# Self attention of a decoder layer: scores from 32-row products of parts instead of 96-row products of stacks

### Which function is being tuned?

```python
q = _split(lora_linear(x, Wq, bq, Bq, Aq))
k = _split(lora_linear(x, Wk, bk, Bk, Ak))
v = _split(lora_linear(x, Wv, bv, Bv, Av))
scores = jnp.einsum('bhqd,bhkd->bhqk', q, k) * SCALE
attn = jax.nn.softmax(scores, axis=-1)
out = jnp.einsum('bhqk,bhkd->bhqd', attn, v)
...
x = _layernorm(x + _L0_attn_ref(x, ...), axis=-1)
x = _layernorm(x + _L0_xattn_ref(x, ctx_2048, ...), axis=-1)
x = _layernorm(x + _L0_ffn_ref(x, ...), axis=-1)
```

### Which lines change?

The stacks and all transfers into them are gone. The high and low parts of all four units stay in memory, in rows of the projection's own order (the host no longer permutes the columns of the q and k weights), and are operands themselves: each score is the sum of three products over 32 rows, written for two heads at a time whose rows are neighbouring groups of 32 partitions. The shift is no row of a stack but a fourth product over one row, of ones with the negated maxima. To have them in the row that belongs to each head, the transpose is replaced by eight products whose stationary operand is one column of maxima broadcast to 32. Maxima and exponentials of two heads come in one slot, every second slot; both heads' banks must be free before the pair starts. The slots are closer together: the first maxima move from slot 7 to 5, the exponentials follow them after 5 slots instead of 6 or 8, the values after 4 instead of 5, and the main part of the cross attention starts at slot 37 instead of 42. The weights' loads no longer wait for the fourth stack, only for the last weight's split.

```diff
-SELF_MAX_AT, SELF_EXP_AFTER, SELF_BIAS_AT = 7, (6, 8), 5
+SELF_MAX_AT, SELF_EXP_AFTER, SELF_BIAS_AT = 5, 5, 5
+SELF_CONSTANTS = 6
+PAIR = 2
...
-    fourth = [mem("weights").sb("sa_qst3", [P, SG, COLS], F32R), Region(nc, r.at, r.end).sb("sa_kst3", [P, SG, COLS], F32R)]
+    mrow = Region(nc, r.at, r.end).sb("sa_mrow", [P, 2, L], F32R)
...
-    part = {n: r.sb(f"sa_part_{n}", [P, COLS], F32R) for n in ["qh", "ql", "kh", "kl"]}
-    third, first, second = [[r.sb(f"sa_{m}st{n}", [P, SG, COLS], F32R) for m in "qk"] for n in (2, 0, 1)]
-    qst, kst = [[stacks[m] for stacks in (first, second, third, fourth)] for m in (0, 1)]
+    part = {}
+    for u in (2, 3, 0, 1):
+        for n in "qk":
+            part[n, u] = [r.sb(f"sa_{n}{m}{u}", [P, COLS], F32R) for m in "hl"]
...
-    mrow = r.sb("sa_mrow", [SG * CC, 2, P], F32R)
+    one = r.sb("sa_one", [P, 1], F32R)
...
-    STACK_AT = {n: PART_AT[n] for n in "qk"}
     MAX_AT = [SELF_MAX_AT + SG * i for i in range(ITEMS)]
-    TURN_AT = [slot + SG for slot in MAX_AT]
-    EXP_AT = [slot + SELF_EXP_AFTER[i // SG] for i, slot in enumerate(MAX_AT)]
-    VALUES_AT = [slot + SG + 1 for slot in EXP_AT]
+    TURN_AT = [slot + SG - 1 for slot in MAX_AT]
+    EXP_AT = [slot + SELF_EXP_AFTER for slot in MAX_AT]
+    VALUES_AT = [slot + SG for slot in EXP_AT]
...
-    STACKED = (96, 96, 96, 112)
+    TERMS = (0, 0), (1, 0), (0, 1)
...
-    m_order = [(MAX_AT[i] + n, 0, (i, n)) for i in range(ITEMS) for n in range(SG)]
+    m_order = [(MAX_AT[i] + n - n % PAIR, 0, (i, n)) for i in range(ITEMS) for n in range(SG)]
...
-        def stack(name, u):
-
-            wait.wait_ge(s_pl, 2 * u + "qk".index(name) + 1)
-            if u == 1:
-                for low in s_llo.values():
-                    wait.wait_ge(low, len(MERGE))
-            elif u == 2:
-                wait.wait_ge(s_merged, DC * len(MERGE))
-            elif u == 3:
-                weights_split(wait, "o")
-                wait.wait_ge(s_xl, DC)
-            dst, parts = (qst, "hlh") if name == "q" else (kst, "hhl")
-            for r in range(3):
-                sp.dma_start(dst[u][r:3 * SDH:3].bitcast(F32),
-                             part[name + parts[r]][:, :].bitcast(F32)).then_inc(s_st[u], 16)
...
-            for i, n in now(slot, EXP_AT, SG):
-                e = SG * i + n
-                wait.wait_ge(s_e, e + 1)
-                wait.wait_ge(s_av, (e - PROBS) // SG + 1)
-                act.activation(prob[:, e % PROBS, :, :], eb[e % 2][:, :], ACT.Exp, scale=S_SCALE).then_inc(s_exp, 1)
-            for i, _ in now(slot - 1, TURN_AT):
-                b, u = divmod(i, SG)
-                wait.wait_ge(s_mfree, m_at[i, "turn"] + 1)
-                for t in range(CC):
-                    act.dma_start(qst[u][96:97, :, b * L + t * P:b * L + (t + 1) * P].bitcast(F32),
-                                  mrow[SG * t:SG * (t + 1), i % 2, :].bitcast(F32)).then_inc(s_row[i % 2], 16)
...
-                    if u:
-                        wait.wait_ge(s_st[u - 1], 96)
-                    act.activation(part[name + "h"][:, :], pj[bank_of[n]][:, :], ACT.Identity,
+                    if u > 1:
+                        wait.wait_ge(s_merged, DC * len(MERGE))
+                    act.activation(part[name, u][0][:, :], pj[bank_of[n]][:, :], ACT.Identity,
...
-            wait.wait_ge(s_copied, SG)
+            wait.wait_ge(s_copied, CC * (b + 1))
...
-            for i, n in now(slot, EXP_AT, SG):
+            for i, n in pairs(slot, EXP_AT):
                 b, u = divmod(i, SG)
                 e = SG * i + n
-                wait.wait_ge(s_row[i % 2], 32 * (i // 2 + 1))
-                wait.wait_ge(s_exp, e - 1)
+                wait.wait_ge(s_mfree, m_at[i, "turn"] + 1)
+                wait.wait_ge(s_exp, e)
                 for t in range(CC):
-                    last = pe.matmul(eb[e % 2][:, t * L:(t + 1) * L],
-                                     kst[u][0:97, n, b * L + t * P:b * L + (t + 1) * P],
-                                     qst[u][0:97, n, b * L:(b + 1) * L], start=True, stop=True)
-                last.then_inc(s_e, 1)
-            for i, n in now(slot, MAX_AT, SG):
+                    keys = slice(b * L + t * P, b * L + (t + 1) * P)
+                    for term, (of_q, of_k) in enumerate(TERMS):
+                        for j in range(PAIR):
+                            pe.matmul(eb[(e + j) % 2][:, t * L:(t + 1) * L], part["k", u][of_k][rows_of(n + j), keys],
+                                      part["q", u][of_q][rows_of(n + j), b * L:(b + 1) * L], start=(term == 0),
+                                      stop=False)
+                    for j in range(PAIR):
+                        row = slice((n + j) * SDH, (n + j) * SDH + 1)
+                        last = pe.matmul(eb[(e + j) % 2][:, t * L:(t + 1) * L], one[row, :].broadcast_to([1, P]),
+                                         mrow[row, i % 2, :], start=False, stop=True)
+                        if t == CC - 1:
+                            last.then_inc(s_e, 1)
+            for i, _ in now(slot, TURN_AT):
+                m = m_at[i, "turn"]
+                wait.wait_ge(s_cst, SELF_CONSTANTS)
+                wait.wait_ge(s_mfree, m)
+                for t in range(CC):
+                    for n in range(SG):
+                        shift = mneg[:, i % 2, SG * t + n:SG * t + n + 1].broadcast_to([P, SDH])
+                        last = pe.matmul(mb[m % 2][rows_of(n), t * P:(t + 1) * P], shift, ident[:, :],
+                                         start=True, stop=True)
+                last.then_inc(s_mb, 1)
+            for i, n in pairs(slot, MAX_AT):
                 b, u = divmod(i, SG)
                 m = m_at[i, n]
-                wait.wait_ge(s_st[u], STACKED[u])
-                wait.wait_ge(s_mfree, m - 1)
+                wait.wait_ge(s_pl, 2 * u + 2)
+                wait.wait_ge(s_ph, 2 * u + 2)
+                wait.wait_ge(s_mfree, m)
                 wait.wait_ge(s_merged, DC * len(MERGE))
                 for t in range(CC):
-                    last = pe.matmul(mb[m % 2][:, t * L:(t + 1) * L],
-                                     qst[u][0:96, n, b * L + t * P:b * L + (t + 1) * P],
-                                     kst[u][0:96, n, b * L:(b + 1) * L], start=True, stop=True)
-                last.then_inc(s_mb, 1)
-            for i, _ in now(slot, TURN_AT):
-                m = m_at[i, "turn"]
-                wait.wait_ge(s_cst, 8)
-                wait.wait_ge(s_mfree, max(m - 1, m_at[i, SG - 1] + 1))
-                pe.transpose(mb[m % 2][0:SG * CC, 0:P], mneg[:, i % 2, :], ident[:, :]).then_inc(s_mb, 1)
+                    queries = slice(b * L + t * P, b * L + (t + 1) * P)
+                    for term, (of_q, of_k) in enumerate(TERMS):
+                        for j in range(PAIR):
+                            last = pe.matmul(mb[(m + j) % 2][:, t * L:(t + 1) * L],
+                                             part["q", u][of_q][rows_of(n + j), queries],
+                                             part["k", u][of_k][rows_of(n + j), b * L:(b + 1) * L],
+                                             start=(term == 0), stop=(term == len(TERMS) - 1))
+                            if t == CC - 1 and term == len(TERMS) - 1:
+                                last.then_inc(s_mb, 1)
...
+            for i, _ in now(slot, TURN_AT):
+                m = m_at[i, "turn"]
+                wait.wait_ge(s_mb, m + 1)
+                wait.wait_ge(s_e, SG * (i - 1))
+                wait.wait_ge(s_xl, DC)
+                dve.tensor_copy(mrow[:, i % 2, :], mb[m % 2][:, 0:L]).then_inc(s_mfree, 1)
...
-            for i, n in now(slot, MAX_AT, SG):
-                m = m_at[i, n]
-                wait.wait_ge(s_mb, m + 1)
-                dve.tensor_reduce(mneg[:, i % 2, n::SG], mb[m % 2][:, :].rearrange("p (t n) -> p t n", t=CC),
-                                  AX.X, ALU.max, negate=True).then_inc(s_mfree, 1)
-            for i, _ in now(slot, TURN_AT):
-                m = m_at[i, "turn"]
-                wait.wait_ge(s_mb, m + 1)
-                wait.wait_ge(s_row[i % 2], 32 * (i // 2))
-                dve.tensor_copy(mrow[:, i % 2, :], mb[m % 2][0:SG * CC, 0:P]).then_inc(s_mfree, 1)
+            for i, first in pairs(slot, MAX_AT):
+                for n in range(first, first + PAIR):
+                    m = m_at[i, n]
+                    wait.wait_ge(s_mb, m + 1)
+                    dve.tensor_reduce(mneg[:, i % 2, n::SG], mb[m % 2][:, :].rearrange("p (t n) -> p t n", t=CC),
+                                      AX.X, ALU.max, negate=True).then_inc(s_mfree, 1)
...
         def stacks(wait, u):
-            wait.wait_ge(s_e, SG * (ITEMS - SG + u + 1))
+
+            wait.wait_ge(s_e, SG * (ITEMS - SG + (2, 4)[u // 2]))
+
+        def last_weight(wait):
+            weights_split(wait, "o")
...
-            left.stacks(wait, 3)
+            left.last_weight(wait)
...
-    def rows_by_group(t, heads):
-
```

(61 more changed lines are left out.)

### Where does the old version spend its time?

One profiled execution on the slowest core, in us unless ns is written; L12 is line 12 of the kernel. 1 busy time (PEld: TensorE's weight loads), 2 busy tenths in 40 slices (PEclk: granted clock), 3 DMA queues, 4 the chain that ended last, 5 costly groups with the idle time before them and its releaser, 6 DMA issues.

```text
span 381.9 us, 4955 instructions; the slowest of 8 cores (366.3 to 381.9 us)
## 1 busy us (share of the span) xinstructions
PE 295.6 (77%) x1668; PEld 177.5 (46%) x1668; DVE 253.7 (66%) x423; ACT 182.6 (48%) x345; POOL 199.5 (52%) x193
## 2 busy tenths in 40 slices
PE   0246995785396888587698799998997988998991
PEld 0124783673254665346344443343342243866650
DVE  1399541451594889498897599879995121895985
ACT  1545431142553636564010589877874689334110
POOL 8456533433196485798600247778722233374572
PEclk9999999696668969689556599999997699999997
DMA  7970987959657435468701663465678530000002
GB/s 169 262 245 1 220 222 171 242 148 222 196 146 176 133 100 172 119 177 147 199 2 48 174 177 114 131 200 174 153 200 223 178 98 0 2 2 0 30 0 82
DMA packets 38120, 52.09 MB, mean 136 GB/s; under 512 B 6945, under 2 KB 20449, under 8 KB 37805
## 3 DMA queue, kind: packets, MB, share of 16 engines
q1 hardware_dynamic: 33263, 42.96, 41.8%
q10 hardware_dynamic: 4832, 8.82, 9.3%
HBM read 31.48 MB, written 7.55 MB: 102 GB/s over the span
## 4 chain that ended last, share of the span: by engine, by line
PE 36%; DVE 21%; DMA 15%; SPq 9%; ACT 6%; issue 5%; POOL 5%; ACTq 1%; POOLq 0%; DVEq 0%
PE bank L1244 6%; PE bank L1199 5%; PE bank L1672 5%; DMA sa_kst<-sa_part_kl 5%; PE bank L1234 4%; PE bank L95 3%; DMA sa_qst<-sa_mrow 3%; PE bank L97 3%; PE bank L96 3%; PE bank L498 2%; DMA sa_lora_raw_a<-lora_a 2%; SPq L317 2%; SPq L950 2%; DVE fw_mag L1487 2%; DMA xa_craw<-c 2%
## 5 line engine op out<-in xcount | busy, mean ns | idle before, releaser
L1303 DVE TENSOR_REDUCE xa_mneg<-bank 128x1 f32<-128x512 f32 x128 | 80.3, 679 | 6.8 <-PE bank L1244 6.5
L1091 ACT ACTIVATE xa_prob<-bank 128x512 f32<-128x512 f32 x128 | 68.4, 603 | 25.1 <-PE bank L1234 24.4
L1474 POOL TENSOR_TENSOR fw_raw<-fw_raw,fw_mag 128x512 f32<-128x512 f32 x40 | 48.0, 1200 | 35.1 <-DVE fw_mag L1487 35.1
L1244 PE MATMUL bank<-xa_kst,xa_qst 63*128 63x512 f32 x128 | 51.6, 511 | 6.1 <-DVE xa_mneg L1303 3.2
L1234 PE MATMUL bank<-xa_qst,xa_kst 64*128 64x512 f32 x128 | 44.5, 510 | 3.3 <-DMA xa_qst<-xa_mrow 2.0
L606 DVE TENSOR_REDUCE sa_mneg<-bank 128x2 f32<-128x512 f32 x32 | 21.7, 682 | 22.9 <-PE bank L545 22.8
L1199 PE MATMUL bank<-xa_prob,xa_v 128*32 128x512 f32 x256 | 36.7, 647 | 0.0
L1234 PEld LDWEIGHTS bank<-xa_qst,xa_kst 64*128 64x128 f32 x128 | 18.4, 200 | 35.7 <-ACT xa_prob L1091 21.4
L415 ACT ACTIVATE sa_prob<-bank 128x512 f32<-128x512 f32 x32 | 19.0, 595 | 32.5 <-PE bank L534 29.6
L1244 PEld LDWEIGHTS bank<-xa_kst,xa_qst 63*128 63x128 f32 x128 | 23.6, 215 | 23.6 <-DVE xa_mneg L1303 16.8
L1608 POOL TENSOR_TENSOR ff_total<-ff_prod,ff_mag 128x512 f32<-128x512 bf16 x16 | 23.4, 1461 | 19.8 <-DVE ff_mag L1701 19.8
(11 more groups left out here) (190 smaller groups left out, 607.4 us busy)
## 6 DMA issues: line engine op xcount, KB each, us to landing
fw_raw<-wg ACTq DMA_DIRECT2D x32, 256.0 KB, 3.9
wg_rounded<-fw_mag SPq DMA_DIRECT2D x32, 128.0 KB, 3.1
ff_wg<-wg_rounded SPq DMA_DIRECT2D x32, 128.0 KB, 3.6
xa_kst<-xa_part_k SPq DMA_DIRECT2D x24, 128.0 KB, 3.7
xa_qst<-xa_part_q SPq DMA_DIRECT2D x24, 128.0 KB, 2.8
sa_qst<-sa_part_qh SPq DMA_DIRECT2D x8, 256.0 KB, 5.0
sa_kst<-sa_part_kh SPq DMA_DIRECT2D x8, 256.0 KB, 5.9
fw_raw<-wo SPq DMA_DIRECT2D x8, 256.0 KB, 3.3
```

Of the source, the lines that this page charges most:

```text
L1091: act.activation(prob[place[e]][:, :], banks[eb[e]][:, :], ACT.Exp, scale=X_SCALE)\
L1244: pe.matmul(banks[mb[m]][:, :], qst[u % 3][rows_of, n // 8, t * P:(t + 1) * P], kst[u % 3][rows_of, n // 8, :], start=True, stop=True).the ...
L1303: dve.tensor_reduce(mneg[:, n // XTURN, column:column + 1], banks[mb[m]][:, :], AX.X, ALU.max, negate=True).then_inc(s_mfree, 1)
L1474: pool.tensor_tensor(raw[:, :], raw[:, :], fmag[i % MADE][:, :], ALU.add).then_inc(s_fs, 1)
```

### How long did it take before?

| | |
|---|---|
| median of 3 runs | 382.96 us (380.74, 382.96, 393.29) |
| the profiled execution | 383.68 us; span of its slowest core 381.9 us |
| spans of the cores | 366.3 to 381.9 us, granted clock 0.870 to 0.893 |
| PE, PEld busy | 295.6 us (77%), 177.5 us (46%) |
| DVE busy | 253.7 us (66%) |
| ACT, POOL busy | 182.6 us (48%), 199.5 us (52%) |
| chain that ended last | PE 36%, DVE 21%, DMA 15%, SPq 9%, ACT 6%, issue 5%, POOL 5% |
| moved by DMA | 52.09 MB |

### What was predicted before the run?

Between 38 and 160 us no engine was taken to bind the kernel, which waits for its own copies. 382.96 less about 30 us of waits plus 14 us of TensorE work gave 367 us, between 355 and 383.

### Did it help?

New time over old: 1.0328, so slower.

The changed kernel took 392.22 us (median of 4 runs, 391.08 to 396.64); the kernel before took 381.85 us (377.92 to 393.29) beside it. The ratio is 1.0328, with a 95% interval of 1.0195 to 1.0462: some 10 us slower, where 16 us less was forecast. Medians here are of all runs, while ratios and intervals leave out those that fell into a slower state, in which a kernel on all cores takes some per cent longer.

A forecast was written before the change was run, and what follows sets the result against it.

The forecast's parts named there:

- The waits of the chain, some 30 us, are what the change takes away.: Between 38 and 160 us: removing stack and row transfers takes at most about 30 us of TensorE idle time, all subtracted.
- The added products cost 14 us, if two heads run side by side.: On TensorE: 0.69 us more per pair of heads, 11 us for 16 pairs, plus perhaps 3 us for the turns.
- Denser work holds the clock nearer to full.: TensorE between 38 and 160 us, granted clock 0.82 before: denser work should hold it nearer to full; no time given.
- A few slots fewer bring the cross attention forward, and nothing gives it back.: From 160 to 300 us: the cross attention simply shifts earlier by what is gained before, with nothing given back or much added.
- The way to the other side that was named,: 32-row products don't overlap: 37 us in all against 30 us of waits removed, about 390 us; slower given 0.09.

### Why was the prediction wrong?

The changed kernel is slower because two costs, TensorE's added products and the closer slots, stand against a gain that was about a fifth of the forecast one. (A slot is one step of the list by which every engine interleaves the phases.) Four kernels show it, as ratios to the kernel before. Without any transfer into a stack, with the slots of before and one product of high parts in place of three: 0.987 (0.979 to 0.996). With all three products: 1.007 (1.000 to 1.014). With the closer slots as well, which is the changed kernel: 1.033 (1.020 to 1.046). With the closer slots and one product: 0.998 (0.994 to 1.002). So from 381.9 us the missing transfers took 6.5 us, the products added 7.9 and the slots 8.9, and that makes the 392.2 us. What turned a result near 1 into a clear loss is the closer slots: first maxima at slot 5 instead of 7, exponentials 5 slots after them instead of 6 and 8, the cross attention's main part from slot 37 instead of 42. The products are as large a cost, but they were in the forecast, at 14 us.

- **"The waits of the chain, some 30 us, are what the change takes away."** This step failed most: 30 us were forecast, and about 6 us came (375.4 us beside 381.9 us, or 1.3%). Even that is rather an upper figure, since the run that shows it has 3.7 us less of score products than the kernel before. The prediction called the 30 us of TensorE's idle time the most that the change can take, and then put all of it into the sum. The price could be seen to be less. The three transfers that it read in the chain of the slowest core lasted 22.95 us together, and TensorE was busy for 17.12 us of that. The shift's transfers alone, taken out of the kernel before, gave 5.4 us (373.6 beside 379.0), although TensorE's waits for them showed 9.9 to 17.3 us in its eight cores. A wait in the chain was taken for time won. That other work of the same slots stood behind each one fits these numbers, but it was not traced wait by wait.
- **"The added products cost 14 us, if two heads run side by side."** The condition held: two 32-row products start every 0.12 us, so a pair's twelve take 0.70 us. The size was near at most. Leaving out two of three terms, 15 us by those rows, gained 13 us with the closer slots (0.998 instead of 1.033) and about 8 us with the old ones (375.4 instead of 383.3 us). The Trainium skill says under "TensorE: Matmul & The Clock Gate", Part 3, that products in different tiles of 32 rows run concurrently in the same array. The trace agrees: 0.12 us for two at once, and 0.115 us for one of 96 rows. The Trainium skill says on the same page, under "Why this matters for your kernels", that one product over 32 rows takes the same time as one over 128. The trace agrees here too: products over 128 rows and 256 columns also start every 0.12 us in the changed kernel.
- **"Denser work holds the clock nearer to full."** Right in the first part. From 42 to 85 us in core 0 TensorE was busy for 43.00 of 43 us at a granted clock of 1.00 (the 2.4 GHz level all the time), against 37.97 us at 0.86 before. From 85 to 185 us the clock stayed where it was, 0.82 against 0.80, a mix of the 2.4 and the 1.2 GHz level. So this help came, and the kernel was slower in spite of it.
- **"A few slots fewer bring the cross attention forward, and nothing gives it back."** This step had the sign wrong. The slots were taken to cost nothing; they cost 9 us (392.2 instead of 383.3 us). The cross attention's first maximum came 8.6 us later than before in core 0 and not sooner. With the old slots ScalarE's longest wait for an exponent's product was 3.7 us and with the closer ones 8.1 us, VectorE's waits for ScalarE in the rounding of weights 4.3 and 14.2 us in total (core 0, 85 to 190 us). From the last self-attention exponential to the first cross-attention maximum it was 27.4 us with the closer slots, 20.8 us with the old ones and 20.8 us before the change (medians of eight cores); with two thirds of the products left out it was still 27.4 us. The likely mechanism is that the slots had carried slack: a late step was made up before anyone stood, and with fewer slots between dependent steps each engine, which works in order, comes to its next instruction before the other's result is there and holds up all behind it. The waits fit this; it was not shown apart from SyncE's queue, which the slots also relieve (below).
- **The way to the other side that was named,** 32-row products that don't overlap and 390 us, had a time near the measured one by accident. They do overlap.

This line is from the kernel before: busy time of the engines in its slowest core, summed over the stretches of the three transfers (7.56, 10.15 and 5.24 us).

```profile
sum 22.95, PE 17.12 PEld 13.21 DVE 3.53 ACT 2.67 POOL 7.97; mean PE 5.71 PEld 4.40 DVE 1.18 ACT 0.89 POOL 2.66
```

These rows show the slots' part: busy time and granted clock in core 0 from 85 to 185 us, first as changed, then with the slots put back.

```profile
85.00:185.00 100.00, 76.30 (x760) 53.94 (x750) 65.53 (x90) 44.16 (x92) 63.58 (x61) 0.82 0.56 152
```

```profile
85.00:185.00 100.00, 81.10 (x738) 57.82 (x738) 70.15 (x97) 42.28 (x87) 65.78 (x64) 0.77 0.54 139
```

VectorE gets through more with the old slots, 97 instructions instead of 90 and 4.6 us more of busy time. TensorE's 4.8 us more are no more work: it has 738 products instead of 760, and they take longer at the lower mean clock. So the clock doesn't explain what the old slots give back, since it is lower with them.

Two rivals were tried. SyncE's queue stood for 18.0 us until the last exponent product, because the cross attention's second stacks lie over parts read to the end. With the memory exchanged so that it didn't stand, the kernel still took 1.017 times the kernel before (1.007 to 1.028), and the 27.4 us became 26.0 us. The intervals overlap, so a gain isn't shown. But that edit left the queue's row of issues: the chain of every core still had a written weight tile, last in a row of SyncE's issues, for 4.3 to 6.4 us. With the old slots, the queue's wait was 5.5 to 7.3 us in place of 17.0 to 18.1 us, and no core's chain had such a tile there. So part of the slots' 9 us may be the queue's. The other rival is a pair's wait for both banks. One head at a time, with as many score products as before the change, took 1.018 times the kernel before (1.012 to 1.024), where the form in pairs took 0.998. That gave nothing back, but its turn of the maxima had moved by a slot, and TensorE waited 17.5 us for the maxima that it needs; the pair's wait alone has no price.

What stays open is how the slots' cost divides between the queue and the hand-offs, and what the eight products of each turn cost. Of the slot numbers, the start of the cross attention's main part alone, put back to 42, gave 1.024 (1.017 to 1.030); with the distances of maxima and exponentials put back as well it was 1.007 (1.000 to 1.014). So those distances carry some 1.7%, with intervals apart, and the start's own part isn't shown.

### What carries over to other kernels?

A wait in the chain is an upper bound of what its removal gives, and a poor one where several phases share the engines in order: look at what else the slot holds, and take the wait out of the old kernel alone to get its price (here 5.4 us for 10 to 17 us of waits). Look also at what the engine that you want to free did during the wait: here TensorE was busy for 17 of 23 us. When a latency goes away, don't draw the schedule together in the same change: here the closer slots alone cost 9 us. Distances between dependent steps can be slack against every other engine's lateness, not only against the transfer that was removed. And when memory is laid out anew, list who waits for each place to be free: a place that is read one item longer can stop a queue that serves several phases (here for 18 us).

### What did the runs show of the hardware that was not expected?

A product over a single row of 256 columns (L523) takes its full turn: two of them side by side take 0.12 us, like two over 32 rows. The granted clock didn't rise with the busy share: it was 0.82 where core 0 was busy for 76 of 100 us and 0.77 where it was busy for 81, with 760 and 738 products. The busy share is itself larger where the clock is lower. A product of 128 rows and 512 columns stands in the chains with 0.23 us at one level and 0.43 us at the other, so a busy TensorE may be a slow one and not one with more work.
